# Storing the first half of the last pass's results after all half tiles are copied, not eight steps before the end

## The edit

The store of the last pass's first half leaves the loop over the steps. Before, GpSimd issued it right after its copy for step 42 of 48, when the product of step 39 was done. Now GpSimd issues it behind the copy of step 47, the last; the wait for the product of step 39 is kept, and the second half follows, as before, when the last product is done. The sum of bytes and the number of DMAs stay the same.

```diff
                     pool.tensor_copy(toep[0:SHIFT, m % TR, :, FROM[1]:FROM[1] + L], toep[SHIFT:128, m % TR, :, L:2 * L]).then_inc(lowered, 1)
-                    if g == PASSES - 1 and m == STEPS - CG // QC + TR - 1:
-                        pool.wait_ge(prod_done, g * STEPS + STEPS - CG // QC + 4)
-                        store(g, 0)
+            pool.wait_ge(prod_done, PASSES * STEPS - CG // QC + 4)
+            store(PASSES - 1, 0)
             pool.wait_ge(prod_done, PASSES * STEPS + 4)
             store(PASSES - 1, STORES - 1)
             for v in range(STORES):
```

## What the kernel has to compute

```python
h = tok(x, ...)                                   # 64 x 252 x 128
xn = layernorm(h)
x = einsum('btw,wvs->btvs', xn, W_proj)           # four projections
f = einsum('tw,wvs->tvs', positional_encoding, W_filt)
y = x[..., 0]
for i in range(3):                                # causal convolution along t, then a product
    y = irfft(rfft(y) * rfft(f[..., i]), n=2 * T)[:, :T] * x[..., i + 1]
h = h + y
...                                               # mixture of experts, retention, a second mixture
```

## Baseline

| what | value |
|---|---|
| time, median of 3 runs (lowest to highest) | 1772.11 us (1768.09 to 1775.27) |
| the profiled execution's own time | 1769.32 us |
| its span in the profile | 1767.5 us |
| TensorE busy, share of the span | 87% |
| GpSimd busy, share of the span | 44% |
| load of half a step's filter rows (`toep<-filt_dram`), 158 KB | 3.3 us from issue to landing (median of 192) |
| quarter of a store (`att_dram<-x_buf`), 504 KB | 8.0 us from issue to landing (median of 16) |

### Profiler output for the unedited kernel

One profiled execution on the slowest core, in us unless ns is written; L12 is line 12 of the kernel. 1 busy time (PEld: TensorE's weight loads), 2 busy tenths in 40 slices (PEclk: granted clock), 3 DMA queues, 4 the chain that ended last, 5 costly groups with the idle time before them and its releaser, 6 DMA issues. The chain is left out here.

```text
span 1767.5 us, 43023 instructions
## 1 busy us (share of the span) xinstructions
PE 1544.6 (87%) x13365; PEld 1240.5 (70%) x13366; DVE 938.9 (53%) x2944; ACT 825.9 (47%) x1586; POOL 776.2 (44%) x1190
## 2 busy tenths in 40 slices
PE   8679999999276569999999879999999982999999
PEld 5468999999265447887788745555655551999998
DVE  4781334234278824555555647777777772333333
ACT  7675533633065333333333146666766641444443
POOL 0351433333254467766666322555555555111111
PEclk9658999999765579999999989999999995999999
DMA  6331165246686421111111030111111112333332
GB/s 169 110 100 40 45 173 164 72 131 176 178 255 181 144 75 52 51 46 47 46 46 44 1 120 20 48 40 36 44 40 41 36 48 75 98 102 101 103 102 93
DMA packets 156333, 154.40 MB, mean 87 GB/s; under 512 B 35258, under 2 KB 141356, under 8 KB 155688
## 3 DMA queue, kind: packets, MB, share of 16 engines
q1 hardware_dynamic: 139304, 119.32, 23.1%
q0 software_dynamic: 16896, 33.33, 6.7%
HBM read 99.63 MB, written 52.93 MB: 86 GB/s over the span
## 5 line engine op out<-in xcount | busy, mean ns | idle before, releaser
L944 POOL DMA_INDIRECT xs_f<-xn_dram,rows x240 | 228.5, 952 | 113.5 <-issue 67.6
L1870 ACT ACTIVATE hid_i<-p_ui,b1e 128x256 f32<-128x256 f32 x280 | 117.6, 471 | 178.8 <-PE p_ui L1823 177.2
L1608 DVE TENSOR_TENSOR probs_g<-p_sc,decay 126x1008 f32<-126x1008 f32 x128 | 153.6, 1200 | 62.6 <-PE p_sc L1375 61.4
L1564 POOL DMA_INDIRECT xs_dram<-xs,idx x128 | 129.2, 1009 | 84.3 <-DVE idx L1676 44.7
L503 PE MATMUL p_c<-x_buf,toep 126*126 126x128 f32 x768 | 150.4, 278 | 14.4 <-POOL toep L551 7.8
L504 PE MATMUL p_c<-x_buf,toep 126*126 126x128 f32 x768 | 148.0, 274 | 0.0
L1069 ACT ACTIVATE hid<-p,b 128x512 f32<-128x512 f32 x128 | 88.0, 687 | 127.3 <-PE p L1000 126.2
L1834 PE MATMUL p_yi<-w,hid_i 128*128 x1120 | 138.6, 277 | 1.9 <-issue 1.1
L1823 PE MATMUL p_ui<-xt_i,w1e 128*128 128x256 f32 x560 | 134.4, 383 | 1.3 <-issue 1.3
L1834 PEld LDWEIGHTS p_yi<-w,hid_i 128*128 128x128 f32 x1120 | 130.4, 192 | 5.5 <-issue 4.7
L503 PEld LDWEIGHTS p_c<-x_buf,toep 126*126 126x126 f32 x768 | 115.4, 190 | 18.2 <-POOL toep L551 10.4
(11 more groups left out here) (236 smaller groups left out, 3182.1 us busy)
## 6 DMA issues: line engine op xcount, KB each, us to landing
toep<-filt_dram SPq DMA_DIRECT2D x192, 158.0 KB, 3.3
xs_i<-xs_dram SPq DMA_DIRECT2D x70, 128.0 KB, 2.0
h_i<-h_dram SPq DMA_DIRECT2D x70, 128.0 KB, 2.0
out<-res SPq DMA_DIRECT2D x70, 128.0 KB, 1.7
h_dram<-ht SPq DMA_DIRECT2D x32, 252.0 KB
att_dram<-x_buf POOLq DMA_DIRECT2D x16, 504.0 KB, 8.0
h<-h_dram SPq DMA_DIRECT2D x16, 504.0 KB
att<-att_dram SPq DMA_DIRECT2D x64, 126.0 KB
```

The costliest lines, as they stand in the source:

```text
L944: pool.indirect_dma_start(xs[:, c % 2, b, :], None, xn_dram[:, :], bass.IndirectOffsetOnAxis(ap=rows[:, p, b * EP + c:b * EP + c + 1], axi ...
L1564: pool.indirect_dma_start(xs_dram[:, :], bass.IndirectOffsetOnAxis(ap=idx[:, w, j:j + 1], axis=0), xs[:, w, j * F:(j + 1) * F], None).then ...
L1608: dve.tensor_tensor(probs[:, n % 2, :, :].rearrange("t (r p) x -> t r (p x)", p=2), p_s[0:HALF, :, 0:2 * HALF], decay[:, :, :].rearrange(" ...
L1870: m = act.activation(hid[:, u, c, :], p_u[u][c // 2][:, c % 2 * RB:(c % 2 + 1) * RB], ACT.Relu, bias=b1e[:, u, c:c + 1])
```

## On the chip

Change in run time: -0.35%.

The changed kernel takes 1767.40 us (median of 20 runs, 1763.28 to 1770.95) against 1772.57 us for the kernel before (20 runs beside them). The ratio is 0.9965, with a 95% interval of 0.9955 to 0.9974. That is faster, but within 0.5%, as forecast; it lies in the stated range, and the gain is larger than the 1.6 us that the sum forecast.

A forecast was written before the change was run, and what follows sets the result against it. DMA engines were taken to bound the end of the last pass. First store at 449.2, plus 18.1 us for both stores and 3.9 for the stage change, gives 471.2 against 472.78: 1.6 us gained, 1770.3 us, range 1766 to 1774.

The forecast's parts named there:

- the sum: End of the last pass: 449.2 + 18.1 + 3.9 puts the next stage at 471.2 instead of 472.78, 1.6 us gained.
- the stall would go, and mostly be given back: Last steps of the last pass: last product ends 8 us earlier, at 451.5; queued stores mostly give that back.
- undisturbed pace: Last steps of the last pass, with the store no longer among the filter loads: 1.81 us a step.
- just as reckoned: First late store: last load issued near 445.0, 3.3 us to land, 0.6 to copy, so the store starts near 449.2.
- The tail: From the first late store's issue to the next stage: 18.1 us for both stores plus 3.9 for the stage change.
- the change of stage: Between the stores' end and the next stage: some 3.9 of today's 12.97 us, with one store priced at 9.05.

## Afterwards

### Why the prediction held, and where its sum was short

**The main cause.** The 2 MB of the early store shared the DMA engines with the last filter loads, and TensorE waited for those loads: the filter loads issued behind 440 us took 8.2 us to land with the store early and 3.2 with it late (medians), and TensorE's waits for half tiles were 5.3 and 0.4 us. With the store early, the last eight products took 21.7 and 22.6 us in two traces; with it late, 14.1 and 14.6. That is some 7.8 us freed. But the same bytes then stand in the tail, where they hide behind almost nothing: from the last product to the next stage it took 13.3 and 13.2 us with one store and 17.9 and 17.5 with two. 3.0 us are left in the first pair of traces and 3.7 in the second, of 1772. With the store left out altogether (other words went out earlier, in the projection) the next stage began 7.6 us sooner than with the store early and 4.6 us sooner than with it late: the whole price of each place. With a store in both places, it began 7.4 us later than with the late one alone.

**That the stall would go, and mostly be given back: right.** The forecast put the last product 8 us earlier and the gain at 1.6 us. The steps did run at their undisturbed pace, 1.76 us each but for one of 2.4, and the first store left 9.6 us after the start of step 41's product, just as reckoned, though in part by luck: step 44's product, at which the last load goes out, started 5.95 us after step 41's where 5.4 was reckoned, and from there to the store it took 3.7 us where 4.2 was. The Trainium skill, in "DMA: Bandwidth & Descriptors", section "Issuing engines are not separate DMA queues", says that DMAs started by different engines run on the same 16 DMA engines and interleave. The trace of the kernel before agrees: GpSimd's store and SyncE's loads together fill the DMA engines for some 8 us, at 289 to 342 GB/s but for the first slice, and GpSimd waited 6.3 us for a load, where its longest wait in the same window with the store late was 1.8.

**The tail: mis-sized.** The forecast took 22.0 us from the first late issue to the next stage: 18.1 us for two stores, as the first pass showed them beside the projection, and 3.9 us for the change of stage, found by giving one store half of the 18.1. Measured were 20.5 us in the changed kernel and 19.9 when it ran again. A second store behind the first costs 7.5 us (20.5 less the 13.0 from issue to next stage with one store), not 9.05: half of a pair is the wrong price for one more. That start-up and last landing are paid once would explain it; no run tested that by itself. These 1.5 us are nearly the whole difference between 1.6 us forecast and 3.0 read from the traces. (The forecast time has a slip of 0.2 us besides: 1772.1 less 1.6 is 1770.5, not 1770.3.)

**What GpSimd does while issuing: at most a part of it.** Issuing four 2 KB DMAs at the old place kept GpSimd 2.03 us there, and the steps took 14.1 us, as without them. The early store's four DMAs kept it 3.0 us, the copy right behind them took 1.25 us instead of 0.60, and TensorE waited 1.6 us for that half tile in one trace and 0.5 in the other; whether the issuing or the bytes made that, no run separates. The longer waits aren't explained by GpSimd's issuing: ScalarE, which issues no DMA, waited 5.9 and 7.8 us for a load with the store early, and in the second trace TensorE's longest wait, 4.8 us, was for ScalarE's half tile.

**What stays open.** The 20 runs of each kernel differ by 5.2 us in the median, the ratio's interval says 4.6 to 8.0 us; the traces show 3.0 to 3.7 us at the end of the pass. In a second comparison the changed kernel came out at 0.9980 (0.9965 to 0.9995), 3.5 us of 1773 (0.9 to 6.2), and that agrees with the traces; set against the kernel before as it was run again there (1775.7 us), it was 5.5 us faster. Behind the pass, where nothing was changed, eight profiled executions, of six kernels, took 1291.2 to 1299.4 us, with the lowest and the highest value both from the changed kernel. So the surplus of the first comparison isn't explained by the change in any row, and which of the two comparisons is nearer isn't settled. Kernels with four small DMAs into an unread tensor took 1771.7 and 1772.3 us wherever those were issued, without a longer pass in either trace; whether the 2 to 4 us that they lost to the changed kernel are more than scatter wasn't settled.

### What to carry to other kernels

A transfer moved out of a busy stretch gives back the stall that it made there, and costs what it takes in the place where it goes: look first whether the new place has idle DMA time before its end is waited for. Here the steps gained 7.6 us, the tail lost 4.6. When you price one more transfer in a queue, take the difference between one and two, not half of two; and count both traces from the last common event ahead of the change, since unchanged code before and behind it scatters by more than such a gain.

### What the runs showed that was not expected

Part of the stall was TensorE's clock. Stretches of the kernel before (us, busy us and instructions of TensorE, its weight loads, VectorE, ScalarE, GpSimd, then the granted clock, DMA share, GB/s):

```profile
450.00:452.00 2.00, 0.41 (x3) 0.41 (x4) 0.00 (x0) 0.00 (x0) 0.61 (x1) 1.00 0.76 259
452.00:454.00 2.00, 1.88 (x13) 1.72 (x12) 1.04 (x2) 0.62 (x1) 0.00 (x0) 0.76 0.23 75
454.00:456.00 2.00, 2.00 (x10) 1.70 (x9) 0.00 (x0) 0.62 (x1) 1.21 (x2) 0.50 0.01 5
```

TensorE's timeline in it:

```profile
446.85 0.38 PE L503 MATMUL p_c<-x_buf,toep 126*126 126x128 f32 x2
447.07 0.38 PE L504 MATMUL p_c<-x_buf,toep 126*126 126x128 f32 x2
...
451.59 0.48 PE L503 MATMUL p_c<-x_buf,toep 126*126 126x128 f32 x2 [3.70 <-POOL toep L551]
...
453.23 0.63 PE L504 MATMUL p_c<-x_buf,toep 126*126 126x128 f32 x2
453.66 0.63 PE L503 MATMUL p_c<-x_buf,toep 126*126 126x128 f32 x2
...
454.72 0.79 PE L503 MATMUL p_c<-x_buf,toep 126*126 126x128 f32 x2
...
456.53 0.38 PE L503 MATMUL p_c<-x_buf,toep 126*126 126x128 f32 x2
```

And GpSimd's copy for the second half of step 46:

```profile
454.06 0.61 POOL L551 COPY toep<-toep 64x504 f32<-64x504 f32 x1 [2.52 <-DMA toep<-filt_dram]
```

After TensorE had waited 3.70 us for a half tile, the granted clock fell to 0.50, its 1.2 GHz level, though the engine was at work again, and pairs of matmuls started 0.43 us apart instead of 0.22. From the product of step 45 to that of step 46 it was 3.96 us instead of 1.76. Not all of that is the clock's: a step has eight such pairs, 1.7 us more at the lower level, but the second four of step 46 could not start before GpSimd's copy ended at 454.67, whatever the clock. Only these four were lost to it: from 454.72 to the next step's start at 456.53 it took 1.81 us, where four pairs behind a wait take some 0.98 at full clock (0.32, as from 451.59 to 451.91, and three times 0.22), so the clock cost some 0.8 us, an estimate from these rows. "TensorE: Matmul & The Clock Gate" in the Trainium skill, section "Part 1: The HAM clock gate", gives 1.2 GHz as the idle and 2.4 GHz as the busy level; the granted 0.50 and 1.00 here agree. In the second trace of the kernel before, the clock was at 0.56 and 0.58 from 454 to 458 us, again around the end of the long wait; in the changed kernel it stood at 1.00 up to 454 us, when TensorE had finished the steps. So the load that came late cost TensorE twice: once in waiting, once in working slowly afterwards.
